# Criss-cross attention on eight cores: row energies at the end of a block's step, their maxima at the head of the next

**Profiler page.** One profiled execution on the slowest core, in us unless ns is written; L12 is line 12 of the kernel. 1 busy time (PEld: TensorE's weight loads), 2 busy tenths in 40 slices (PEclk: granted clock), 3 DMA queues, 4 the chain that ended last, 5 costly groups with the idle time before them and its releaser, 6 DMA issues.

```text
span 569.0 us, 10413 instructions; the slowest of 8 cores (557.9 to 569.0 us)
## 1 busy us (share of the span) xinstructions
PE 460.2 (81%) x3903; PEld 305.6 (54%) x3903; DVE 383.1 (67%) x682; ACT 260.6 (46%) x638; POOL 93.6 (16%) x138
## 2 busy tenths in 40 slices
PE   0499999999989999987879999999587765442780
PEld 0245544545435555544657777777586665442770
DVE  2799888898768888875767777777665733321540
ACT  0467676767656666654756667776620000000000
POOL 1021212121242222102312222222110000000000
PEclk9999999999989999999999999999987955655755
DMA  5447677766454555597899999999989997999988
GB/s 148 166 137 237 211 220 207 216 214 208 115 152 115 165 151 163 144 248 213 218 239 278 283 297 303 295 295 283 289 247 245 300 358 218 311 329 229 302 327 332
DMA packets 126049, 133.85 MB, mean 235 GB/s; under 512 B 6448, under 2 KB 117040, under 8 KB 126000
## 3 DMA queue, kind: packets, MB, share of 16 engines
q1 hardware_dynamic: 95088, 88.10, 54.4%
q10 hardware_dynamic: 30912, 45.09, 24.8%
HBM read 87.17 MB, written 46.01 MB: 234 GB/s over the span
## 4 chain that ended last, share of the span: by engine, by line
DMA 29%; PE 26%; DVE 20%; ACT 14%; SPq 3%; issue 3%; ACTq 1%; DVEq 0%
PE bank L1030 13%; DMA col_tile<-v_dram 11%; DVE xl L771 7%; PE pair L1152 7%; DMA x_last<-in_x 6%; ACT xh L591 5%; DMA out<-planes 4%; ACT row_st L631 4%; DMA col_tile_moved<-v_dram 3%; PE pair L1190 2%; ACT col_exp L700 2%; DVE stats L801 2%; DMA wqk_in<-in_wqkT 2%; DVE xl_mid L778 2%; DMA v_tile<-v_dram 2%
## 5 line engine op out<-in xcount | busy, mean ns | idle before, releaser
L1152 PE MATMUL pair<-roww,v_tile 128*128 128x192 f16 x864 | 78.8, 249 | 12.8 <-DVE planes L973 6.4
L1152 PEld LDWEIGHTS pair<-roww,v_tile 128*128 128x128 f16 x864 | 72.4, 99 | 20.7 <-DVE planes L973 8.9
L997 DVE SCALAR_TENSOR_TENSOR planes<-pair,u_col,planes 128x384 f32<-128x384 f32 x54 | 32.3, 615 | 48.6 <-PE pair L1190 48.6
L794 DVE SCALAR_TENSOR_TENSOR v_tile<-bank,v_tile 128x512 f16<-128x512 f32 x72 | 49.0, 682 | 9.6 <-ACT v_tile L644 8.9
L771 DVE SCALAR_TENSOR_TENSOR xl<-x_block,sc_tab,xh 128x1536 f16<-128x1536 f32 x24 | 43.6, 1818 | 12.9 <-ACT xh L591 12.8
L1190 PE MATMUL pair<-colw,col_tile 96*128 96x96 f16 x528 | 36.6, 244 | 19.1 <-DMA col_tile<-v_dram 15.7
L644 ACT ACTIVATE v_tile<-bank 128x512 f16<-128x512 f32 x72 | 42.5, 591 | 18.8 <-PE bank L1030 17.4
L631 ACT ACTIVATE row_st<-pair,stats 96x96 f32<-96x96 f32 x96 | 31.0, 330 | 39.5 <-DVE stats L801 39.5
L1030 PE MATMUL bank<-wv_hi,xh_mid 128*128 128x512 f16 x112 | 43.5, 388 | 3.3 <-DVE xl_mid L778 1.2
L973 DVE SCALAR_TENSOR_TENSOR planes<-pair,u_row,planes 128x384 f32<-128x384 f32 x72 | 40.5, 610 | 7.5 <-PE pair L1152 6.9
L1190 PEld LDWEIGHTS pair<-colw,col_tile 96*128 96x128 f16 x528 | 33.2, 120 | 21.5 <-issue 17.6
(11 more groups left out here) (150 smaller groups left out, 949.6 us busy)
## 6 DMA issues: line engine op xcount, KB each, us to landing
x_block<-in_x ACTq DMA_DIRECT2D x24, 768.0 KB, 4.9
v_dram<-v_tile SPq DMA_DIRECT2D x72, 256.0 KB, 3.0
planes<-in_x SPq DMA_DIRECT2D x24, 576.0 KB, 6.5
out<-planes ACTq DMA_DIRECT2D x18, 768.0 KB, 18.7
v_tile<-v_dram SPq DMA_DIRECT2D x52, 256.0 KB, 7.2
col_tile<-v_dram SPq DMA_DIRECT2D x30, 384.0 KB, 14.5
x_mid<-in_x ACTq DMA_DIRECT2D x28, 256.0 KB, 3.3
col_tile_moved<-v_dram SPq DMA_DIRECT2D x18, 384.0 KB, 28.4
```

Of the source, the lines that this page charges most:

```text
L794: dve.scalar_tensor_tensor(out=v_tile[tile_slot(q)][:, :, 1, :], in0=v_ps[q % 2].rearrange("p (g c) -> p g c", g=CH), scalar=1.0 / P_SCALE ...
L997: dve.scalar_tensor_tensor(out=columns, in0=c_ps[t % 8].rearrange("p (l n) -> p n l", l=L), scalar=u_col[:, 0:1], in1=columns, op0=ALU.mul ...
L1152: last = pe.matmul(into[:, j * S:(j + 2) * S], v[:, g, half, :], roww[b % 2][:, a, 2 * j:2 * j + 2, :].rearrange("p s n -> p (s n)"), star ...
```

**Starting point.**

| what | before |
|---|---|
| time, median of 3 runs | 603.33 us (569.64 to 627.68) |
| profiled execution: its own time | 570.89 us |
| span of its slowest core (core 4) | 569.0 us |
| spans of the eight cores | 557.9 to 569.0 us |
| PE / DVE / ACT / POOL busy | 81% / 67% / 46% / 16% |
| granted TensorE clock, 20 to 160 us | 1.00 |
| DMA share, 40 to 140 us | 65% to 74% |

**Task.**

```python
# x: (8, 512, 96, 96); q and k have 64 channels, v has 512
q = jnp.einsum('nchw,oc->nohw', x, wq) + bq[None, :, None, None]
k = jnp.einsum('nchw,oc->nohw', x, wk) + bk[None, :, None, None]
v = jnp.einsum('nchw,oc->nohw', x, wv) + bv[None, :, None, None]
e_row = jnp.einsum('ncyx,ncyi->niyx', q, k)
e_col = jnp.einsum('ncyx,ncix->niyx', q, k)
e_col = jnp.where(diag, NEG, e_col)
attn = jax.nn.softmax(jnp.concatenate([e_row, e_col], axis=1), axis=1)
a_row, a_col = attn[:, :w], attn[:, w:]
out = jnp.einsum('niyx,ncyi->ncyx', a_row, v) + jnp.einsum('niyx,ncix->ncyx', a_col, v)
return gamma * out + x
```

**Change tried.** For TensorE, a block's row energies move from the next step (ahead of that step's values) to the end of the block's own step, behind its values and the spread of a scale. For the vector engine, the maxima of the block before move from behind the powers to the head of the step. At the end of the stage the last maxima go ahead of the last low half of values. ScalarE, GpSimd and the transfers keep their order.

```diff
@@ vector engine
             for b in range(NB):
+                if b > 0:
+                    row_max(b - 1)
                 if b + 1 < NB:
                     split_lo(b + 1)
                 else:
@@
                 if b + 2 < NB:
                     block_powers(b + 2)
                 if b > 0:
-                    row_max(b - 1)
                     value_lo(b - 1)
                 if b + 2 < NB:
                     block_scale(b + 2)
                 if b + 3 < NB:
                     block_amax(b + 3)
+            row_max(NB - 1)
             value_lo(NB - 1)
-            row_max(NB - 1)
@@ TensorE
                 if b + 2 < NB:
                     turn_amax(b + 2)
                 if b > 0:
-                    row_energies(b - 1)
                     early_values(b)
                 if b + 2 < NB:
                     spread_scale(b + 2)
-            row_energies(NB - 1)
+                row_energies(b)
```

**Forecast.** The prediction took a 5.63 us loop through vector engine and ScalarE to bound the first stage, then TensorE at about 5.36 us: 20 x 0.27 = 5.4 us saved, 570 - 5 = 565 us, range 557 to 602 us.

**Outcome.** New time over old: 1.0057, so slower.

| what | before | after |
|---|---|---|
| time, median of 20 runs each | 571.06 us | 573.68 us |
| ratio to before, with its 95% interval | | 1.0057 (1.0037 to 1.0078) |
| profiled execution: its own time, span of its slowest core | 570.89, 569.0 us | 574.32, 572.4 us |
| first to last split of the first stage, mean of 8 cores | 132.2 us | 135.1 us |
| the same, shortest to longest core | 131.7 to 132.9 us | 133.8 to 136.8 us |

The 603.33 us of before was the median of three runs, two of them disturbed; the ratio leaves such runs out. The change made the kernel 0.6% slower, some 3.3 us, and the first stage alone is 2.9 us longer (135.1 - 132.2). So most of the loss lies where the change acts. A split is the vector engine's L771, one for each block.

The account below looks back on a forecast made before the run.

Parts of the forecast that it names:

- The loop through the maxima: First stage: split, maxima, exponentials and high half bound a step at 5.63 us; the change cuts this, ending 34.9 us of waits.
- What is left as a bound: First stage after the cut: only each engine's own work, 5.04 us on the vector engine, about 5.36 us on TensorE.
- The size of TensorE's step: First stage, TensorE: 5.16 us plus 0.2 us for two small scale matmuls, about 5.36 us, so 0.27 us gained per step.
- The way to the other side: End of TensorE's step: waiting row energies hold the next projection; at 0.5 us each, steps take 5.9 us, kernel about 575 us.

**Why the prediction was wrong.**

The change moved a block's row energies to the end of its step on TensorE and their maxima to the head of the next step on the vector engine. It was forecast to save about 5 us (565 us against 570); it lost 0.57% (0.37% to 0.78%), 573.68 against 571.06 us. That the time still lies in the forecast range, 557 to 602 us, and within 2% is no merit of the mechanism: the upper end was set by the spread of three times of before.

**The loop through the maxima: right.** The forecast held that the first stage was bound by a loop of split (the vector engine's part of each block of x), maxima, exponentials and high half, and that the change cuts it. After the change the wait of ScalarE for the maxima, 34.9 us on the slowest core before, is gone, and a step that nothing else holds takes 5.52 us instead of 5.64.

**What is left as a bound: the step that failed.** The forecast went on that after the cut only each engine's own work bounds a step. It left out the buffers that the exponentials are written to. There are two, so a block's exponentials wait for the store of the block two back, and that store is late: the queue of stores takes it only behind the next block's values, 6.3 us after its data are made. From its issue to the need of its buffer there were 4.64 us before the change; with the exponentials ready earlier in the step there are 3.28 us. Its landing grew at the same time: the median of a core was 2.1 to 2.9 us before and is 3.2 to 3.8 us after, with single stores up to 6.3 us. So ScalarE waits for the store 8.8 to 11.8 us on each core, TensorE's energies behind it 4.0 to 5.3 us, and steps of up to 8.1 us stand between those of 5.52.

**The main cause, shown by taking it away.** It is this wait for the store. With a third buffer for the exponentials and all else as changed, the wait vanishes, the first stage from its first to its last split takes 129.6 us instead of 135.1, and the kernel takes 0.9935 of before (0.9907 to 0.9962). With two buffers and the exponentials ahead of the values in the queue of stores it takes 0.9943 (0.9913 to 0.9973). The kernel before with the third buffer stays at 1.0004. So the changed order by itself gains 2.6 us of the stage (132.2 - 129.6) and the wait costs 5.5 us (135.1 - 129.6), which leaves the 2.9 us that the stage grew by.

**Why the landing grew.** The change moved the load of x too, though the diff does not touch it: it follows the projection in ScalarE's queue, and now goes out 2.9 us ahead of the store instead of 1.35 us behind it. With half of each load of x left out (from the fifth block on, one run), the landing is back at 2.1 to 2.4 us, TensorE's energies wait at most 0.5 us on a core and the stage takes 129.8 us. With the whole load issued earlier in the step, the landing is 2.6 us on seven cores and 3.4 us on one, the stage takes 132.0 us and the kernel 1.0020 of before (0.9988 to 1.0051). It takes both, the shorter room and the slower landing: with the room short and the landing quick (half loads) the stage takes 129.8 us, and with landings still slow (3.1 to 5.4 us) but the store issued some 5 us sooner it takes 129.8 us as well, 0.2 us above the third buffer. The load of x is not all that can slow a store: in the kernel before with a third buffer, two cores had landings of 3.8 and 4.1 us with the load behind the store, and no run here names the reason. The Trainium skill, Trainium Kernel Development and Optimization, section Key Constraints, says that DMAs issued from the queues of SyncE, ScalarE and GpSimd run on the same 16 DMA engines and interleave. The trace agrees: SyncE's store lands later when ScalarE's load is issued ahead of it (3.4 us against 2.1 us on the slowest cores).

**Why only some steps are long.** After the change, 38 of the 40 waits of TensorE for exponentials stand at the same five blocks on the eight cores, and in each of the 38 the store behind the wait was in flight together with a load of 16 KB of instructions. Such stores landed in 4.8 us and the others in 3.5 us, in the median, against 3.28 us of room. Before the change the medians were 3.6 and 2.3 us, against 4.64 us. With half of each load of x left out they still landed in 3.7 us, and 34 of the 35 waits of ScalarE that are left are for them. This is read from the transfers in the traces; no run takes these loads away, so their part is not shown.

**The size of TensorE's step: too small.** It was summed as 5.16 us from the end of the stage plus 0.2 us for the two small matmuls of the scale. With the third buffer, where the path runs through TensorE alone, it is 5.52 us, so that term is 0.36 us: the two take 0.15 and 0.11 us in the chain, and the projection ahead of the first takes 2.06 us where it was read as 1.95 us. Even without the store's wait the gain was 0.12 us in a step, not 0.27, and 2.6 us in the stage, not 5.4.

**The way to the other side: half right.** The forecast named, as the way to a slower kernel, the energies waiting at the end of TensorE's step for the swapped halves or the exponentials, with the next projection behind them. That is where the time is lost, but not of itself and not in each step: it comes in 4 to 6 steps of a core, when the store has held the exponentials. With the energies moved alone and the maxima left behind the split, it comes in 11 to 16 steps of a core, and that kernel takes 1.0116 of before (1.0069 to 1.0162).

The Trainium skill, Perfetto Trace Analysis, section Identifying Performance Opportunities (Optimization Strategy), says that the same gap repeating on the engine that should be saturated can mean too little memory for the next tile, such as too few buffers. The cause here agrees, but the gap is not the same each time: on the slowest core TensorE waited for the exponentials in four steps, up to 2.3 us, and not at all in the others.

**What to carry to other kernels.**

Before a producer is moved earlier, list all that it waits for, the reuse of its output buffers too: a wait that the old order hid stands in no list of waits, but the room from the store's issue to the next write of its buffer can be read from the timeline. In a queue of stores, an entry whose data come early should not stand behind one whose data come late; changing that order alone was worth as much as a third buffer here. And a new order of the engines moves the transfers against each other as well, so a landing read from the old trace need not hold in the new one. Where the room is short, compare it with the slowest landings and not with the median, and look what else was in flight with them.

**What the runs showed of the hardware that was not expected.**

On the slowest core after the change, TensorE's last long wait (2.3 us for the exponentials) came with a stretch at the lower of its two clock levels, 1.2 GHz. The windows of core 6 show it: the stretch, busy time of PE, PEld, DVE, ACT and POOL, then the granted clock, DMA share and GB/s.

```profile
146.00:148.00 2.00, 1.47 (x8) 0.48 (x6) 1.49 (x6) 0.00 (x0) 0.55 (x2) 1.00 0.57 129
148.00:150.00 2.00, 0.21 (x2) 0.25 (x4) 1.33 (x1) 1.74 (x9) 0.00 (x0) 0.87 0.68 207
150.00:152.00 2.00, 2.00 (x13) 1.16 (x13) 1.22 (x2) 1.58 (x2) 0.00 (x0) 0.50 0.00 0
152.00:154.00 2.00, 2.00 (x11) 0.92 (x10) 1.06 (x1) 0.08 (x1) 0.00 (x0) 0.77 0.00 0
154.00:156.00 2.00, 2.00 (x11) 0.94 (x11) 1.09 (x4) 1.87 (x9) 0.69 (x2) 1.00 0.38 113
```

TensorE was busy for 0.21 us of the window from 148 to 150 us, in which the clock fell, and the projection behind the wait took 3.14 us instead of 2.06. On that core the wait thus cost 1.1 us beyond its own length in the projection alone. Two more cores fell to 1.2 GHz within the stage, both just behind a wait of 1.7 us (core 0 at 110.0 us, core 4 at 133.0 us), and these are the cores with steps of 8.06 us; core 3 waited 2.1 us and did not fall. In the profiles of the kernel before and of the one with the third buffer no core fell between 35 and 160 us.
